# A four-layer recurrent kernel: where GpSimd's operations, the routing, the expert products and one scan operand are placed in a step

## The diff under test

Six things change. GpSimd's low halves of units 0, 1, 2, 3 and 5 move to later steps, of z every second one moves to VectorE, and the power for the routing's sigmoid moves three steps earlier, so that no step of a chunk has two such operations. `leaked` on GpSimd goes away: VectorE's s_pre reads the state itself, in two operations (one for each half of the width), and its factor 2 is taken out by the tanh's scale. The routing takes seven steps in place of eight and runs before the cell update, after the sums, in place of behind it. x1 moves from `late` to `early`, and the sum of unit 8 from `early` to `late`. TensorE does the up products of a step ahead of the down products. ScalarE's gates no longer wait for `f_summed`, and h no longer for `o_act`.

```diff
-ORDER = {"gate": 0, "down": 1, "up": 1, "turn": 2, "router": 3}
+ORDER = {"gate": 0, "up": 1, "down": 2, "turn": 3, "router": 4}
...
-SUM_EARLY_AT = {2: 8, 3: 9, 4: 11, 5: 12, 6: 14, 8: 16, 9: 18}
-SUM_LATE_AT = {1: 7, 7: 15}
-HID_LO_AT = {0: 3, 1: 5, 2: 5, 3: 6, 4: 9, 5: 10, 6: 12, 7: 13, 8: 14, 9: 16}
-X1_AT, X1_SPLIT_AT, LOGITS_AT, POW_AT, ROUTING_AT = -16, -15, -13, -8, -7
+SUM_EARLY_AT = {2: 8, 3: 9, 4: 11, 5: 12, 6: 14, 9: 18}
+SUM_LATE_AT = {1: 7, 7: 15, 8: 16}
+HID_LO_AT = {0: 4, 1: 6, 2: 7, 3: 8, 4: 9, 5: 11, 6: 12, 7: 13, 8: 14, 9: 16}
+X1_AT, X1_SPLIT_AT, LOGITS_AT, POW_AT, ROUTING_AT = -16, -15, -13, -11, -8
...
# gpsimd
-                if p is not None:
+                if p is not None and p % 2 == 0:
                     pool.wait_ge(z_ready, p + 1)
...
-                    pool.tensor_tensor(leaked[:, :, :], was, leak[:, :, :], ALU.mult).then_inc(leaked_ready, 1)
# scalar
                     act.wait_ge(ig_summed, s + 1)
-                    act.wait_ge(f_summed, s + 1)
...
-                        act.activation(s_hi[...], s_pre[:, :, :], ACT.Tanh).then_inc(s_hi_ready, 1)
+                        act.activation(s_hi[...], s_pre[:, :, :], ACT.Tanh, scale=0.5).then_inc(s_hi_ready, 1)
# vector: routing's u 6 joins u 5, u 7 becomes u 6; x1 moves from late(s) to early(s)
             def late(s):
+                p = part_at(s, Z_AFTER + 1)
+                if p is not None and p % 2 == 1:
+                    dve.wait_ge(z_ready, p + 1)
+                    dve.tensor_tensor(z_p[1][:, :, :], z[:, p % 2].rearrange("p k t b -> p k (t b)"), z_p[0][:, :, :],
+                                      ALU.subtract).then_inc(z_split, 1)
...
                 late(s)
+                route_step(s)
                 if 0 <= s < T:
...
-                route_step(s)
                 if 0 <= scan < T:
...
+                    wait(dve, s_hist_ready, scan)
                     dve.wait_ge(s_gated, scan + 1)
-                    dve.wait_ge(leaked_ready, scan + 1)
-                    dve.scalar_tensor_tensor(out=s_pre[:, :, :], in0=gated[:, :, :], scalar=0.5,
-                                             in1=leaked[:, :, :], op0=ALU.mult, op1=ALU.add).then_inc(s_pre_done, 1)
+                    for k in range(KD):
+                        was = condT[:, k, :] if scan == 0 else \
+                            s_hist[:, (scan - 1) // PART % 2, k, (scan - 1) % PART, :]
+                        ins = dve.scalar_tensor_tensor(out=s_pre[:, k, :], in0=was, scalar=leak2[:, k:k + 1],
+                                                       in1=gated[:, k, :], op0=ALU.mult, op1=ALU.add)
+                    ins.then_inc(s_pre_done, 1)
...
-                    dve.wait_ge(o_act, s + 1)
                     dve.wait_ge(tanh_done, s + 1)
```

More of the change, by code:

```diff
@@ L142, in build @@
         leak_p = pair("leakW", [P, 2 * KD, D])
-        keep = sb("keep", [P, KD])
-        leak = sb("leak", [P, KD, B])
+        leak2 = sb("leak2", [P, KD])
         bias_row = sb("bias_row", [P, P])
@@ L204, in build @@
         gated = sb("gated", [P, KD, B])
-        leaked = sb("leaked", [P, KD, B])
         s_pre = sb("s_pre", [P, KD, B])
@@ L245, in build @@
         f_summed, ig_summed, o_summed = sem("f_summed"), sem("ig_summed"), sem("o_summed")
-        igf_act, o_act = sem("igf_act"), sem("o_act")
+        igf_act = sem("igf_act")
         parts_done, cell_done, tanh_done = sem("parts_done"), sem("cell_done"), sem("tanh_done")
@@ L250, in build @@
         s_done, s_sig, s_gated, s_pre_done = sem("s_done"), sem("s_sig"), sem("s_gated"), sem("s_pre_done")
-        s_hi_ready, s_lo_ready, leaked_ready = sem("s_hi_ready"), sem("s_lo_ready"), sem("leaked_ready")
+        s_hi_ready, s_lo_ready = sem("s_hi_ready"), sem("s_lo_ready")
         s_hist_ready = sem("s_hist_ready")
@@ L349, in _ @@
             pool.tensor_tensor(s_lo[:, 0], condT[:, :, :], s_hi[:, 0], ALU.subtract).then_inc(s_lo_ready, 1)
-            pool.tensor_tensor(leaked[:, :, :], condT[:, :, :], leak[:, :, :], ALU.mult).then_inc(leaked_ready, 1)
             def split_biases():
@@ L480, in _ @@
                     act.activation(now[:, 4 * HB:5 * HB], gate_sums[:, s % 2, 3 * HB:4 * HB], ACT.Tanh,
-                                   scale=0.5 / SCALE).then_inc(o_act, 1)
+                                   scale=0.5 / SCALE)
                     act.wait_ge(cell_done, s + 1)
@@ L486, in _ @@
                     if scan < T - 1:
-                        act.activation(s_hi[:, (scan + 1) % 2], s_pre[:, :, :], ACT.Tanh).then_inc(s_hi_ready, 1)
-                    act.activation(s_hist[:, scan // PART % 2, :, scan % PART, :], s_pre[:, :, :], ACT.Tanh)\
+                        act.activation(s_hi[:, (scan + 1) % 2], s_pre[:, :, :], ACT.Tanh, scale=0.5).then_inc(s_hi_ready, 1)
+                    act.activation(s_hist[:, scan // PART % 2, :, scan % PART, :], s_pre[:, :, :], ACT.Tanh, scale=0.5)\
                        .then_inc(s_hist_ready, 1)
@@ L514, in _ @@
             dve.wait_ge(w_vecs, 16 * 2)
-            link(dve.tensor_scalar(keep[:, :], vecs[:, 2, :], -1.0, 1.0, ALU.mult, ALU.add))
-            link(dve.tensor_copy(leak[:, :, :], keep[:, :].unsqueeze(2).broadcast_to([P, KD, B])))
+            link(dve.tensor_scalar(leak2[:, :], vecs[:, 2, :], -2.0, 2.0, ALU.mult, ALU.add))
             assert links[0] == CH_STATE
@@ L578, in routing @@
                     dve.tensor_scalar(even[:, :], denom[:, :], 1e-9, 0.5, ALU.is_le, ALU.mult).then_inc(route, 1)
-                if u == 6:
                     after(11)
@@ L582, in routing @@
                     dve.tensor_scalar(evened[:, :], chosen[:, :], even[:, 0:1], None, ALU.mult).then_inc(route, 1)
-                if u == 7:
+                if u == 6:
                     after(13)
@@ L648, in early @@
                         glu_hid(c, 1, hid_p[0])
-            def late(s):
+                    if v == X1_AT:
+                        dve.wait_ge(x_here[c % 2], 16 * (c // 2 + 1))
+                        if c == 0:
+                            dve.wait_ge(two_ready, 1)
+                        dve.tensor_tensor(x1T[:, c % 3].rearrange("p k (t b) -> p k t b", b=B),
+                                          x_in[:, c % 2].rearrange("p k (t b) -> p k t b", b=B),
+                                          two_plus_gate[:, :, :].unsqueeze(2).broadcast_to([P, KD, STEPS, B]),
+                                          ALU.mult).then_inc(x1_ready, 1)
+            def late(s):
+                p = part_at(s, Z_AFTER + 1)
[3 more added lines that the diff above has]
+                                      ALU.subtract).then_inc(z_split, 1)
                 for c, v in live(s):
@@ L662, in late @@
                             glu(c, q)
[L663 to L670, removed]
             def route_step(s):
@@ L678, in route_step @@
                            .then_inc(logits_ready, 1)
-                    if ROUTING_AT <= v < ROUTING_AT + 8:
+                    if ROUTING_AT <= v < ROUTING_AT + 7:
                         routing(c, v - ROUTING_AT)
@@ L920 @@
 CONSTS = 6
-CH_STATE = 3
+CH_STATE = 2
 BIAS_STEPS = 10
```

## The computation

```python
# layer 2, a token xf, t its condition
shared = silu(xf @ w1) * (xf @ w3) @ w2
s = sigmoid(concat(xf, t) @ router_W);  topk_idx = top_k(s + router_bias, 2)
routed = sum over the two e of gates[e] * (gelu(xf @ W1e[e]) @ W2e[e])
x = x + ((shared + routed) / 3)
# layer 3, one step
A = x_t @ Wx + b + h @ Wh
c = sigmoid(A_f) * c + sigmoid(A_i) * tanh(A_g);  h = sigmoid(A_o) * tanh(c)
# layer 4, one step
gate = sigmoid(s @ Wh.T + z_t @ Wz.T + b)
s = tanh(s * (1 - alpha) + gate * z_t)
```

## Baseline

| what | value |
|---|---|
| time, median of 3 runs | 1380.95 us (1380.05 to 1383.25) |
| the profiled execution: its time, its span | 1379.71 us, 1377.9 us |
| TensorE matmul, weight load, share of the span | 92%, 85% |
| VectorE, ScalarE, GpSimd | 81%, 51%, 42% |
| mean granted TensorE clock | 0.969 |
| chain that ended last, TensorE and VectorE | 43%, 41% |

### Its profile

One profiled execution on the slowest core, in us unless ns is written; L12 is line 12 of the kernel. 1 busy time (PEld: TensorE's weight loads), 2 busy tenths in 40 slices (PEclk: granted clock), 3 DMA queues, 4 the chain that ended last, 5 costly groups with the idle time before them and its releaser, 6 DMA issues.

```text
span 1377.9 us, 82383 instructions
## 1 busy us (share of the span) xinstructions
PE 1273.8 (92%) x33812; PEld 1170.7 (85%) x33812; DVE 1121.3 (81%) x6480; ACT 705.7 (51%) x3748; POOL 580.1 (42%) x1589
## 2 busy tenths in 40 slices
PE   4799999999999999999999999999999999999974
PEld 3688888989888888888888888888888888988873
DVE  5788888888878888888888888888888888888763
ACT  3545555555555555555555555555555555555543
POOL 3424444444444444444444444444444444444322
PEclk9999999999999999999999999999999999999955
DMA  8000000000000000000000000000000000000000
GB/s 278 6 7 12 11 6 12 11 10 11 12 7 11 11 10 11 12 11 6 12 12 10 12 12 10 8 12 10 12 12 12 6 12 11 6 8 8 8 6 8
DMA packets 34635, 22.67 MB, mean 16 GB/s; under 512 B 19281, under 2 KB 33233, under 8 KB 34257
## 3 DMA queue, kind: packets, MB, share of 16 engines
q1 hardware_dynamic: 33024, 17.31, 4.3%
q10 hardware_dynamic: 1232, 0.10, 0.1%
HBM read 13.20 MB, written 4.19 MB: 13 GB/s over the span
## 4 chain that ended last, share of the span: by engine, by line
PE 43%; DVE 41%; issue 9%; ACT 4%; SPq 1%; DMA 1%; POOL 0%; DVEq 0%; POOLq 0%
PE fo_ps L757 12%; PE ig_ps L757 11%; DVE gate_sums L684 10%; PE tok_ps L757 8%; PE scan_ps L757 7%; PE up_ps L757 6%; DVE moe_sum L601 6%; DVE parts L701 5%; DVE h_both L726 4%; ACT cell_gates L471 3%; DVE gated L712 3%; DVE s_pre L717 2%; DVE x1T L667 2%; DVE hid L616 1%; DVE cell_gates L707 1%
## 5 line engine op out<-in xcount | busy, mean ns | idle before, releaser
L418 POOL TENSOR_TENSOR s_lo<-s_hist,s_hi 128x16 f16<-128x16 f32 x511 | 114.9, 225 | 643.4 <-ACT s_hist L488 643.4
L757 PE MATMUL fo_ps<-h_both,Wh_lo 128*128 128x8 f16 x4096 | 255.0, 168 | 60.5 <-DVE h_both L726 49.6
L757 PEld LDWEIGHTS fo_ps<-h_both,Wh_lo 128*128 128x128 f16 x4096 | 176.0, 96 | 134.1 <-DVE h_both L726 115.9
L471 ACT ACTIVATE cell_gates<-gate_sums 128x48 f32<-128x48 f32 x512 | 124.4, 243 | 290.2 <-DVE gate_sums L684 286.8
L400 POOL TENSOR_TENSOR hid_lo<-hid,hid_hi 128x256 f16<-128x256 f32 x320 | 217.0, 682 | 91.8 <-DVE hid L616 36.1
L757 PE MATMUL fo_ps<-h_both,Wh_hi 128*128 128x16 f16 x4096 | 250.6, 169 | 0.3
L684 DVE TENSOR_REDUCE gate_sums<-fo_ps 128x16 f32<-128x32 f32 x1024 | 189.2, 185 | 74.0 <-PE fo_ps L757 68.2
L480 ACT ACTIVATE cell_gates<-gate_sums 128x16 f32<-128x16 f32 x512 | 110.5, 216 | 175.6 <-DVE gate_sums L684 175.6
L757 PE MATMUL up_ps<-x_hi,W1e_hi 128*128 128x128 f16 x1024 | 192.7, 221 | 3.3 <-DVE hid L616 3.3
L757 PE MATMUL up_ps<-x_lo,W1e_hi 128*128 128x128 f16 x1024 | 192.7, 221 | 0.0
L757 PE MATMUL up_ps<-x_hi,W1e_lo 128*128 128x128 f16 x1024 | 192.6, 221 | 0.0
(11 more groups left out here) (163 smaller groups left out, 4689.7 us busy)
## 6 DMA issues: line engine op xcount, KB each, us to landing
x_in<-x_dram SPq DMA_DIRECT2D x32, 128.0 KB, 2.5
out_dram<-y SPq DMA_DIRECT2D x64, 64.0 KB, 1.9
W1e_sb<-W1e_dram SPq DMA_DIRECT2D x4, 512.0 KB, 9.7
W2e_sb<-W2e_dram SPq DMA_DIRECT2D x4, 512.0 KB, 9.5
w_sb<-w_dram SPq DMA_DIRECT2D x3, 512.0 KB, 8.9
Wx_sb<-Wx_dram SPq DMA_DIRECT2D x1, 1024.0 KB, 8.8
Wh_sb<-Wh_dram SPq DMA_DIRECT2D x1, 1024.0 KB, 10.7
gateW<-L_W_dram SPq DMA_DIRECT2D x2, 256.0 KB, 3.4
```

The lines of the kernel that those rows point to most:

```text
L418: pool.tensor_tensor(s_lo[:, (scan + 1) % 2], was, s_hi[:, (scan + 1) % 2], ALU.subtract)\
L471: act.activation(now[:, 0:3 * HB], gate_sums[:, s % 2, 0:3 * HB], ACT.Tanh, scale=0.5 / SCALE)\
L757: return mm(to, w, a, start=start, stop=True, skip_group_check=True)
```

## On the chip

The edit cost 0.99% of the run time.

| what | before | after |
|---|---|---|
| time, median | 1380.5 us (4 runs, 1379.31 to 1383.25) | 1393.66 us (4 runs, 1391.16 to 1397.26) |
| ratio to before | | 1.0099, 95% interval 1.0077 to 1.0120 |
| profiled execution, span | 1377.9 us | 1389.1 us |
| VectorE, GpSimd, share of the span | 81%, 42% | 84%, 34% |
| mean granted TensorE clock | 0.969 | 0.960 |

The change made the kernel 1% slower. The granted clock of the stretch from 300 to 1200 us is 0.99 of full speed in both, so the clock does not explain it.

What follows compares the result with a forecast made beforehand. The prediction took a latency loop through TensorE, VectorE and ScalarE as the bound, not an engine's total. Its terms, 2.0 us a chunk, made 64 us; two thirds, 44 us, left 1337 us, range 1302 to 1368 us.

Steps and rivals of the forecast that it cites:

- The loop itself: TensorE, VectorE and ScalarE in turn up to the next h: TensorE's 115.9 us idle for h is about what can be won.
- The price of the split s_pre: VectorE ahead of h: one added operation, given only as one of three reasons for taking two thirds of the gain.
- a gain of 64 us: Whole loop: delays from routing and wide GpSimd operations removed, 0.4 + 0.4 + 0.2 + 1.0 = 2.0 us a chunk, 32 chunks.
- The routing's move: VectorE, cell update to h: routing runs while VectorE waits for gates, saving 4 x 0.26 = 1.0 us a chunk.
- GpSimd's operations in steps of their own: VectorE beside GpSimd: wide operation moved 0.4 us, pair taken apart 0.4, fifth unit's moved from beside y 0.2, a chunk.
- The way to slower that was named: Down products: TensorE waits 0.3 us for each of five low halves, 48 us lost, half the gain, near 1407 us.

## Afterwards

### Why the prediction was wrong

The forecast was 1337 us; the kernel took 1393.7 us, against 1380.5 us before. The main cause is shown: the scan's s_pre, made in two VectorE operations that read their factor from a column of memory, delays the next h in every step. With one s_pre operation and `leaked` on GpSimd put back alone, the changed kernel took 1299.9 us, 94 us less; with the two operations alone put into the kernel before, that one took 1487.3 us, about 106 us more. The loop itself was read rightly: with one s_pre, TensorE's first weight loads stood idle for h for 43.9 us, in place of 115.9 before and 156.0 after the change.

- **The price of the split s_pre is the step that failed.** It had no term of its own: with the z splits (half of the subtractions for z's low halves, moved to VectorE) and TensorE's own work it was to take a third off a gain of 64 us, some 20 us for all three. It costs 94 us. s_pre stands ahead of h in VectorE's order. From the cell update to h it is 0.66 us a step with the two operations and 0.46 us with one: 0.20 us, and 512 x 0.20 = 102 us. The forecast named the added operation and did not set it against the tanh of the cell, for which h waits in any case. The tanh ends 0.42 us behind the start of the cell update; with one operation h starts 0.03 us later, with two 0.23 us. What goes beyond the tanh is paid nearly in full, 94 of 102 us.
- **What of it costs the time.** With a constant as factor, which leaves alpha out, the two operations cost 33 us in place of 94 (1332.6 us): 61 us are the column's. The other 33 us go with s_pre starting 0.27 us behind `gated` in place of 0.20. That the new wait on the state in front of s_pre makes this delay is argued from what a second wait cost h (the single signal, below); it was not tried by itself.
- **The routing's move came out near its size, in part by luck.** The forecast had 4 x 0.26 = 1.0 us a chunk of 16 steps, 32 us in 32 chunks, since the routing would run while VectorE waits for the gates. With the two operations undone, moving the routing back costs 28 us (1327.8 against 1299.9 us); with them kept, 42 us (1435.2 against 1393.7 us). The routing does not fit wholly into that wait, as it meets GpSimd's wide operations there: between 300 and 1200 us, its operations `biased` grew from 153 to 581 ns and `norm` from 151 to 574 ns in the mean, and after the change the stretch from the sums of the f, i and g products to the product of their gates (`parts`) was 0.78 us a chunk longer than before. With one s_pre the move takes 1.68 us a chunk off the stretch from the cell update to h and adds 0.87 us ahead of the gates' product; the forecast had the first too small and the second not at all.
- **The single signal for h had no term and is worth 23 us.** With one s_pre and both signals put back, the kernel took 1323.0 us in place of 1299.9. h starts 0.10 us behind the tanh with two waits and 0.03 us with one. It hid part of the loss and was no part of the forecast.
- **GpSimd's operations in steps of their own.** The forecast had 0.4 + 0.4 + 0.2 us a chunk, 32 us. It was not undone alone. With one s_pre the changed kernel stands 82 us below the one before; less 28 for the routing and 23 for the signal, about 31 us are left for this and for the rest of the change together, if the parts add up. The traces bear its size out: between 300 and 1200 us the cell update lasted 0.58 us in two steps of a chunk and 0.36 us in a third before, and 0.17 to 0.18 us in every step after, about 1.0 us a chunk.
- **The balance.** All but the two operations gained 82 us (1299.9 against 1381.6 us, the kernel before in the same rounds), and the two operations lost 94: 12 us slower. The result has 13, against 1380.5 us.
- **The way to slower that was named did not come about.** It had TensorE waiting for low halves that are made in the step that needs them, 48 us. The first matmuls of the experts' down products were idle for 2.9 us in all after the change, and those on the low halves not at all.

### What to carry to other kernels

In a loop bound by latency, every operation in program order between the last input and the result needs a price of its own: line up when the awaited signal comes and when the engine gets to the result, and count what goes beyond. Taking work off an idle engine is no gain by itself: GpSimd's `leaked` took 0.23 us a step off the path and was replaced by 0.20 us on it. Changes of the same loop that help and harm hide each other, so undo them one at a time before the whole is thrown away: here all but one part together is 5.8% faster.

### What the runs showed of the hardware

- A scalar operand read from a column of memory slows a short VectorE operation: s_pre of 128 x 8 took 224 ns with the column and 163 ns with a constant, the second of two started 0.14 us behind the first in place of 0.08, and the operation behind them (h) 0.14 us behind the second in place of 0.08. In a loop of 512 steps that was 61 us.
- A second wait is not always free, though its signal comes first. An operation began 0.03 us behind the end of what it waited for where that was the only wait (h waiting for the tanh), and 0.10 to 0.11 us behind it where another wait stood ahead (h waiting for o's gate, whose end came 0.11 us before the tanh's, and then for the tanh; s_pre waiting for the state and then for `gated`). With the pending wait first and a wait on `leaked` behind it, s_pre began 0.03 us behind the end of `gated` (0.20 against a duration of 0.17). No run turned the order of two waits alone, so that the order is what matters stays open.
- Beside a wide GpSimd operation of 0.67 us, VectorE operations with two tensor inputs in SBUF, of 128x1 to 128x16, grew from 0.15 to 0.18 us to 0.57 to 0.58 us, and x1 (128x256), moved out of its way, fell from 838 to 419 ns; `denom_eps`, with one tensor input, kept its 0.14 us.
